# A quantised feed-forward: who rounds the inner tiles and makes the diagonals

## The edit

ScalarE makes both sets of diagonals and scales and rounds the inner tiles (after the GELUs of the next group, ahead of the evictions). Its normalising of the input, before in one piece ahead of the second normalising, goes tile by tile behind each GELU. Four semaphores are new; TensorE waits for the diagonals where it needs them.

```diff
--- before.py
+++ after.py
@@ -2181,7 +2181,7 @@
         loads = [(w1, "w1"), (w2, "w2"), (ln1_w, "ln1_w"), (ln1_b, "ln1_b"), (b1, "b1"), (ln2_w, "ln2_w"),
                  (ln2_b, "ln2_b"), (b2, "b2")]
         ones = sb("ones", [P, P])
-        minus_round = sb("minus_round", [P, 1])
+        minus_round, plus_round = sb("minus_round", [P, 1]), sb("plus_round", [P, 1])
         absum, w_mean, w_scale, w_back = (sb(n, [P, 2]) for n in ("absum", "w_mean", "w_scale", "w_back"))
         pad = sb("pad", [P, 1])
         mv2 = sb("mv2", [P, NT, 2])
@@ -2204,6 +2204,8 @@
         vstep, coef_ready, xn_ready = sem("vstep"), sem("coef_ready"), sem("xn_ready")
         q1_ready, q1_turned, q1T_ready = sem("q1_ready"), sem("q1_turned"), sem("q1T_ready")
         h_ps, g_ready, root_ready, gn_ready = sem("h_ps"), sem("g_ready"), sem("root_ready"), sem("gn_ready")
+        scale1_ready, scale2_ready, diag1_ready, diag2_ready = (sem("scale1_ready"), sem("scale2_ready"), sem("diag1_ready"),
+                                                                sem("diag2_ready"))
         q2_ready, q2_turned, q2T_ready = sem("q2_ready"), sem("q2_turned"), sem("q2T_ready")
         o_ps, x_done = sem("o_ps"), sem("x_done")
         NLOAD = 16 * len(loads)
@@ -2221,27 +2223,35 @@
         def _(pool):
             nc.gpsimd.memset(ones[:, :], 1.0).then_inc(const_ready, 1)
             nc.gpsimd.memset(minus_round[:, :], -ROUND).then_inc(const_ready, 1)
-            pool.wait_ge(const_ready, 2)
+            nc.gpsimd.memset(plus_round[:, :], ROUND).then_inc(const_ready, 1)
+            pool.wait_ge(const_ready, 3)
 
         @block.scalar
         def _(act):
-            act.wait_ge(const_ready, 2)
+            act.wait_ge(const_ready, 3)
             act.wait_ge(coef_ready, 1)
 
-            def normalized(i):
-
-                after(act, q1_turned, i * PAIRS)
+            def normalized(i, t):
+
+                if t == 0:
+                    after(act, q1_turned, i * PAIRS)
+                n = i * LT + t
+                nc.scalar.activation(h1[:, t, :], X[:, n, :], ACT.Identity, bias=shift[:, n:n + 1],
+                                     scale=r1[:, n:n + 1]).then_inc(xn_ready, 1)
+
+            def diagonals(dst, inv):
+
                 for t in range(LT):
-                    n = i * LT + t
-                    ins = nc.scalar.activation(h1[:, t, :], X[:, n, :], ACT.Identity, bias=shift[:, n:n + 1],
-                                               scale=r1[:, n:n + 1])
-                ins.then_inc(xn_ready, 1)
+                    ins = nc.scalar.activation(dst[:, t, :], ident[:, :], ACT.Identity, scale=inv[:, t:t + 1])
+                return ins
 
             def first_layer(i):
 
+                act.wait_ge(scale1_ready, i + 1)
+                after(act, h_ps, i * LT)
+                diagonals(diag1, inv1).then_inc(diag1_ready, 1)
                 for h in range(PAIRS):
                     act.wait_ge(q1_turned, i * PAIRS + h + 1)
-                    after(act, h_ps, i * LT)
                     nc.scalar.activation(q1T[:, :, 2 * h * P:2 * (h + 1) * P], ps_q[:, :, :], ACT.Identity,
                                          bias=minus_round[:, 0:1]).then_inc(q1T_ready, 1)
                 if i > 1:
@@ -2250,6 +2260,17 @@
                     act.wait_ge(h_ps, i * LT + t + 1)
                     nc.scalar.activation(g[i % 2][:, t, :], ps_h[t % 2][:, :], ACT.Gelu,
                                          scale=f1[i % 2][:, t:t + 1]).then_inc(g_ready, 1)
+                    if i + 1 < ITER:
+                        normalized(i + 1, t)
+
+            def rounded(i):
+
+                act.wait_ge(scale2_ready, i + 1)
+                for t in range(LT):
+                    nc.scalar.activation(g[i % 2][:, t, :], g[i % 2][:, t, :], ACT.Identity, bias=plus_round[:, 0:1],
+                                         scale=a2[:, t:t + 1]).then_inc(q2_ready, 1)
+                after(act, o_ps, i * PAIRS)
+                diagonals(diag2, inv2).then_inc(diag2_ready, 1)
 
             def second_norm(i):
 
@@ -2267,14 +2288,14 @@
                         nc.scalar.activation(q2T[:, t, h * HALF:(h + 1) * HALF, :], ps_q2[h][:, :, :], ACT.Identity,
                                              bias=minus_round[:, 0:1]).then_inc(q2T_ready, 1)
 
-            normalized(0)
+            for t in range(LT):
+                normalized(0, t)
             first_layer(0)
             for i in range(ITER):
-                if i + 1 < ITER:
-                    normalized(i + 1)
                 second_norm(i)
                 if i + 1 < ITER:
                     first_layer(i + 1)
+                rounded(i)
                 second_turned(i)
 
         @block.vector
@@ -2289,7 +2310,7 @@
                                                    op0=ALU.mult, op1=ALU.mult))
             nc.vector.memset(pad[:, :], 0.0).then_inc(coef_ready, 1)
             dve.wait_ge(loaded, NLOAD)
-            dve.wait_ge(const_ready, 2)
+            dve.wait_ge(const_ready, 3)
             for k, w in enumerate((w1, w2)):
                 ch.link(nc.vector.tensor_reduce(absum[:, k:k + 1], w[:, :, :], AX.XY, ALU.add, apply_absolute_value=True))
             nc.vector.memset(pad[:, :], 0.0).then_inc(summed, 1)
@@ -2302,7 +2323,7 @@
                 ch.link(nc.vector.tensor_scalar(w[:, :, :], w[:, :, :], ROUND, -1.0, ALU.subtract, ALU.max))
                 nc.vector.tensor_scalar(q[:, :, :], w[:, :, :], 1.0, None, ALU.min).then_inc(w_ready, 1)
 
-            def quant_scale(src, a, f, inv, diag, w):
+            def quant_scale(src, a, f, inv, w):
 
                 ch.link(nc.vector.tensor_reduce(amax[:, :], src, AX.X, ALU.max, apply_absolute_value=True))
                 ch.link(nc.vector.tensor_scalar(amax[:, :], amax[:, :], EPS, None, ALU.max))
@@ -2310,16 +2331,15 @@
                 ch.link(nc.vector.tensor_scalar(f[:, :], amax[:, :], w_back[:, w:w + 1], 1.0 / 127.0, ALU.mult, ALU.mult))
                 ch.mark(nc.vector.tensor_scalar(a[:, :], rec[:, :], 127.0, None, ALU.mult))
                 ch.link(nc.vector.reciprocal(inv[:, :], f[:, :]))
-                for t in range(LT):
-                    nc.vector.tensor_scalar(diag[:, t, :], ident[:, :], inv[:, t:t + 1], None, ALU.mult)
 
             def round_input(i):
 
-                dve.wait_ge(xn_ready, i + 1)
+                dve.wait_ge(xn_ready, (i + 1) * LT)
                 ch.link(nc.vector.tensor_tensor(h1[:, :, :], h1[:, :, :], over(ln1_w, LT), ALU.mult))
                 ch.link(nc.vector.tensor_tensor(h1[:, :, :], h1[:, :, :], over(ln1_b, LT), ALU.add))
-                after(dve, h_ps, i * LT)
-                quant_scale(h1[:, :, :], a1, f1[i % 2], inv1, diag1, 0)
+                after(dve, diag1_ready, i)
+                quant_scale(h1[:, :, :], a1, f1[i % 2], inv1, 0)
+                nc.vector.memset(pad[:, :], 0.0).then_inc(scale1_ready, 1)
                 for t in range(LT):
                     ins = nc.vector.tensor_scalar(h1[:, t, :], h1[:, t, :], a1[:, t:t + 1], ROUND, ALU.mult, ALU.add)
                     if t % 2:
@@ -2350,11 +2370,9 @@
                 for t in range(LT):
                     (ch.mark if t < LT - 1 else ch.link)(
                         nc.vector.tensor_tensor(v[:, t, :], v[:, t, :], ln2_b[:, :], ALU.add))
-                after(dve, o_ps, i * PAIRS)
-                quant_scale(v[:, :, :], a2, f2[i % 2], inv2, diag2, 1)
-                for t in range(LT):
-                    nc.vector.tensor_scalar(v[:, t, :], v[:, t, :], a2[:, t:t + 1], ROUND, ALU.mult,
-                                            ALU.add).then_inc(q2_ready, 1)
+                after(dve, diag2_ready, i)
+                quant_scale(v[:, :, :], a2, f2[i % 2], inv2, 1)
+                nc.vector.memset(pad[:, :], 0.0).then_inc(scale2_ready, 1)
 
             def add_out(i, h):
 
@@ -2396,6 +2414,7 @@
                             mm = nc.tensor.transpose(ps_q[:, c, t * P:(t + 1) * P], h1[:, 2 * h + t, c * P:(c + 1) * P],
                                                      ident[:, :])
                     mm.then_inc(q1_turned, 1)
+                pe.wait_ge(diag1_ready, i + 1)
                 for t in range(LT):
                     pe.wait_ge(q1T_ready, i * PAIRS + t // 2 + 1)
                     after(pe, g_ready, i * LT + t - 1)
@@ -2420,6 +2439,7 @@
 
             def second_layer(i):
 
+                pe.wait_ge(diag2_ready, i + 1)
                 for h in range(PAIRS):
                     after(pe, x_done, i * PAIRS + h)
                     for t in range(2):
```

## What the kernel has to compute

```python
def act_quant_fake(x):
    scale = 127.0 / jnp.clip(jnp.max(jnp.abs(x), axis=-1, keepdims=True), EPS, None)
    return jnp.clip(jnp.round(x * scale), -128.0, 127.0) / scale
...
h = layernorm(x, ln1_w, ln1_b)
h = bitlinear(h, w1, b1)
h = jax.nn.gelu(h, approximate=False)
h = layernorm(h, ln2_w, ln2_b)
out = bitlinear(h, w2, b2)
```

## The kernel as it stood

| | |
|---|---|
| median of 3 runs | 3480.41 us (3462.2 to 3494.49) |
| the profiled execution | 3472.03 us |
| its span | 3469.8 us |
| VectorE busy, whole span | 2347.0 us (68%) |
| ScalarE busy, whole span | 1664.6 us (48%) |
| TensorE busy, whole span | 2919.1 us (84%) |
| first to last GELU of the stage | from 1420.3 to 1656.9 us |

### Profiler output for the unedited kernel

How to read it: one execution, slowest core, us unless ns; L and a number is a source line. 1 busy time by engine, 2 the same in 40 slices (tenths; PEclk the granted TensorE clock), 3 DMA queues, 4 the chain that set the end, 5 groups by cost and what they waited for, 6 DMA issues and landing times. The chain is left out here.

```text
span 3469.8 us, 60158 instructions
## 1 busy us (share of the span) xinstructions
PE 2919.1 (84%) x21554; PEld 2098.7 (60%) x21563; DVE 2347.0 (68%) x5371; ACT 1664.6 (48%) x3106; POOL 1140.9 (33%) x772
## 2 busy tenths in 40 slices
PE   5888888888779997477589999999889978987997
PEld 3666666666556775244355555555456756876987
DVE  5999999999963444799756666666334435653665
ACT  3666667667642342345324455555434435642332
POOL 2888888888830000000000000000000002234666
PEclk9989999999987998788869999999878988967999
DMA  3212121212110001000110111111011230034553
GB/s 126 98 49 98 49 97 49 97 49 97 49 65 21 16 13 36 18 0 1 36 19 11 21 21 21 21 21 21 6 64 31 52 54 17 1 150 172 187 196 126
DMA packets 59716, 197.31 MB, mean 57 GB/s; under 512 B 12607, under 2 KB 36927, under 8 KB 49511
## 3 DMA queue, kind: packets, MB, share of 16 engines
q1 hardware_dynamic: 54215, 179.91, 16.3%
q0 software_dynamic: 5280, 14.44, 1.1%
HBM read 153.46 MB, written 15.36 MB: 49 GB/s over the span
## 5 line engine op out<-in xcount | busy, mean ns | idle before, releaser
L360 POOL TENSOR_TENSOR mamba_u<-mamba_dtx,mamba_bc 128x1024 f32<-128x1024 f32 x256 | 598.5, 2362 | 144.2 <-PE mamba_ps_y L623 144.1
L446 ACT ACTIVATE mamba_ps_decay<-mamba_dt,mamba_a 128x256 f32<-128x256 f32 x1024 | 426.2, 463 | 218.6 <-DVE mamba_hc L533 153.0
L524 DVE TENSOR_TENSOR_SCAN mamba_ps_decay<-mamba_ps_decay,mamba_u 128x1024 f32<-128x1024 f32 x192 | 439.3, 2288 | 11.1 <-POOL mamba_u L360 11.1
L1778 ACT ACTIVATE self_prob<-self_ps_t 128x1024 f32<-128x1024 f32 x256 | 255.1, 1023 | 199.8 <-DVE self_ps_t L1887 169.5
L2005 PE MATMUL self_ps_s<-self_qk 16*128 16x256 f32 x1968 | 297.3, 422 | 56.4 <-DVE self_top L1876 48.3
L2031 PE MATMUL self_ps_t<-self_qk 20*128 20x256 f32 x2048 | 302.1, 416 | 1.8 <-ACT self_prob L1778 1.8
L1876 DVE CUSTOM_DVE_ANT_0 self_sums<-self_ps_s,self_bias 128x256 f32<-128x256 f32 x492 | 179.3, 421 | 154.6 <-PE self_ps_s L2005 140.8
L1310 DVE TENSOR_REDUCE cross_top<-cross_ps_s 128x8 f32<-128x960 f32 x128 | 148.2, 1158 | 192.7 <-PE cross_ps_s L1441 192.7
L1716 POOL TENSOR_TENSOR self_ao<-self_part 128x512 f32<-128x512 f32 x16 | 20.4, 1277 | 778.2 <-DVE self_part L1904 778.2
L2005 PEld LDWEIGHTS self_ps_s<-self_qk 16*128 16x128 f32 x1968 | 177.9, 195 | 151.9 <-DVE self_top L1876 93.8
L533 DVE TENSOR_TENSOR mamba_hc<-mamba_ps_decay,mamba_bc 128x1024 f32<-128x1024 f32 x192 | 235.1, 1224 | 9.9 <-DVE mamba_ps_decay L524 2.6
(11 more groups left out here) (423 smaller groups left out, 6351.2 us busy)
## 6 DMA issues: line engine op xcount, KB each, us to landing
mamba_bc<-mamba_rows SPq DMA_DIRECT2D x32, 2048.0 KB, 9.5
dealt<-in_moe_w_dram SPq DMA_DIRECT2D x39, 1024.0 KB
self_qk<-self_stage SPq DMA_DIRECT2D x128, 96.0 KB, 3.8
cross_q<-cross_q SPq DMA_DIRECT2D x32, 224.0 KB, 3.0
experts_got<-rows SPq DMA_DIRECT2D x39, 128.5 KB, 2.3
X<-in_x_dram SPq DMA_DIRECT2D x4, 1024.0 KB, 8.7
cross_q<-cross_topT SPq DMA_DIRECT2D x256, 2.0 KB
scratch<-X SPq DMA_DIRECT2D x16, 256.0 KB, 6.8
```

The costliest lines, as they stand in the source:

```text
L360: nc.gpsimd.tensor_tensor(u[:, g % NU, :, :], dtx[k][:, m:m + 1, :].broadcast_to([P, Q, N]), bc[k][:, Q * q:Q * (q + 1), :], ALU.mult).the ...
L446: ins = nc.scalar.activation(decay_of(g)[:, s, :], dt[k][:, m, :], ACT.Exp, scale=a[:, m, Q * q + s:Q * q + s + 1])
L524: nc.vector.tensor_tensor_scan(flat(h_of(g)), flat(decay_of(g)[:, :, :]), flat(u[:, g % NU, :, :]), 0.0, ALU.mult, ALU.add).then_inc(h_rea ...
L1778: nc.scalar.activation(prob[n % RING][:, 2 - 2 * e:4 - 2 * e, :, :].rearrange("p j a n -> p j (a n)"), ps_t[1 - e][:, :, :], ACT.Exp).then ...
```

## Forecast, written ahead of the run

VectorE paced the feed-forward, but ScalarE's work ahead of the evictions would make it wait: a group takes 33.83 + 3.95 - 0.8 + 0.4, about 37.4 us. Seven distances +25, tail +4, start -1 us give 3508 us, range 3480 to 3535.

## Measured

The kernel now needs 0.76% more time.

The changed kernel takes 3501.8 us (median of 20 runs, 3486.1 to 3525.61), the kernel before 3475.37 us (20 runs, 3459.22 to 3494.49). The ratio is 1.0076, with a 95% interval of 1.0053 to 1.0100: 26 us slower.

A forecast was written before the change was run, and what follows sets the result against it.

The forecast's parts named there:

- VectorE bounds the stage before, and would be relieved of about 4.2 us a group: Feed-forward: VectorE hardly idles in a 33.83 us group; moving inner rounding and both sets of diagonals saves an estimated 4.2 us.
- The first eviction moves from 2.55 us to 6.5 us after the reciprocal: ScalarE, after the second quantisation's reciprocal: 0.3 us, rounding 4.6 us and diagonals 1.6 us come before the first eviction.
- a lag of 0.4 us: ScalarE: a last normalising after the last GELU may hold it 0.4 us more in each group.
- The diagonals were put at 1.6 us for four: ScalarE, ahead of the first eviction: four diagonals of 128 elements, estimated at 1.6 us from 0.591 us per 256-element tile.
- The evictions and the second layer behind them keep their 8.90 us: From first eviction to addition of the output: still 8.90 us, so the addition comes at 15.4 us instead of 11.45 us.
- VectorE stands over 7 us at the addition: VectorE at the addition of the output: done with its statistics at 8 us, it waits over 7 us.
- What follows on VectorE loses only the first diagonals, 0.8 us of 22.38: VectorE, from the addition to the next reciprocal: 22.38 us before, less 0.8 us for the first diagonals.
- Seven distances of +3.55 us give +25 us: Feed-forward: a group grows from 33.83 to about 37.4 us, which over seven distances between reciprocals gives +25 us.
- the tail +4 us: End of the feed-forward, outside the seven distances between reciprocals: 4 us longer.
- the start -1 us: Beginning of the feed-forward, outside the seven distances between reciprocals: 1 us shorter.
- The other side: Feed-forward: evictions and second layer run packed, VectorE's wait vanishes, 34 us saved, 3446 us; faster by over 1% got 6%.

## Afterwards

### Why the prediction was right, and which terms were off

The prediction was 3508 us, 28 us or 0.8% over the kernel before, with 58% for a change within 1%; measured were 3501.8 us, 26 us or 0.76% over it. The range given, 3480 to 3535 us, was wide: its lower end is no change at all. So the sum's terms say more on whether the mechanism was right than the range does, and two of them were right in part by luck.

**The main cause of the measured outcome.** The four rounding passes of the inner tiles stand on ScalarE ahead of the first eviction of their transposes. The first half of TensorE's second layer, which follows those evictions, ends 15.85 us after the reciprocal of the second quantisation instead of 11.20, and VectorE, 4.1 us lighter in work, stands 7.8 us at the addition of its output, which starts at 15.89 us instead of 11.45. With the rounding put back on VectorE and all else of the change kept, a group (from one such reciprocal to the next) fell from 37.5 to 32.26 us, below the 33.83 us of the kernel before, and the ratio to that kernel was 0.9937. With the rounding alone on ScalarE a group took 37.54 us. With all of the change kept and only VectorE's order altered, so that it rounds the next group's input before that addition, it took 34.0 us: most of what was lost was that wait (about 1 us of this gain goes with a first layer that ran at full granted clock there). And with the same work on ScalarE, but each tile's evictions directly behind the next tile's rounding, it took 34.15 us: that order gives back 3.35 of the 3.67 us lost, some 2.3 by closer packing and 1.0 by a start of the rounding that came sooner as the first layer ran faster. What still keeps that kernel from 32.26 us is ScalarE's own serial time, 10.4 us from the first rounding to the last eviction, behind which VectorE still waits 4.46 us.

Point by point:

- *VectorE bounds the stage before, and would be relieved of about 4.2 us a group.* It was: 37.50 us less the wait of 7.79 us is 29.7 us of work, 4.1 us under 33.83 us.
- *The first eviction moves from 2.55 us to 6.5 us after the reciprocal, and to 6.9 us with a lag of 0.4 us.* Measured 7.03 us. This was partly luck: the sum held because two terms were off against each other. The diagonals were put at 1.6 us for four, from the 0.591 us of a tile of 256 elements, and took 1.17 us up to the first eviction. The start of the rounding was put at 0.7 us after the reciprocal (0.3 and the lag of 0.4), and was 1.33 us. The last normalising held ScalarE 0.49 us of it; the rest is the last GELU, which came later: TensorE ran the first layer at a granted clock of 0.56 in the stretch ahead of the first GELU, against 0.74 in the group of the kernel before that the sum was taken from. "ScalarE: Activation LUTs", in the Trainium skill, section "What ACT_TABLE_LOAD costs", would have sized the diagonals better: 280 ns and 0.833 ns for each of 128 elements is 387 ns, and operations that follow each other overlap by 93 ns, by which four end after an estimated 1.27 us; the trace agrees, with 1.27 us for the row of four (from start of the first to end of the last).
- *The evictions and the second layer behind them keep their 8.90 us.* The addition came 8.86 us after the first eviction, but this too was partly luck. In the kernel before VectorE waited for nothing at that addition, so its 8.90 us were VectorE's own arrival. The evictions and the first half of the second layer were done 8.65 us after the first eviction there, at a granted clock of 0.81, and within 7.6 to 7.7 us in three other groups of the same trace, at 1.00. In the changed kernel, at 0.70, they took 8.82 us.
- *VectorE stands over 7 us at the addition.* 7.79 us.
- *What follows on VectorE loses only the first diagonals, 0.8 us of 22.38.* It took 21.61 us.
- *Seven distances of +3.55 us give +25 us, the tail +4 us, the start -1 us.* From the first to the last reciprocal of the second quantisation 258.24 us instead of 233.43, +24.8 (single distances grew by 2.7 to 4.2 us); the tail 18.93 us instead of 15.06, +3.9; the start 42.02 us instead of 43.37, -1.4. Together +27.3 us.
- *The other side, that the evictions run packed and VectorE's wait vanishes (3446 us).* They didn't run packed: from the first to the end of the last ScalarE took 7.0 us (1531.87 to 1538.90) against 6.8 us before. Only two buffers take the transposes, so TensorE transposes one half tile for each eviction, and all but the first tile's transposes lay undone while ScalarE rounded, though the next tiles were already rounded one by one. No run gave the transposes more buffers, so what packing could have won is not shown.

### What to carry to other kernels

Before moving work from the engine that is never idle to one that is idle half of the time, look at which side of the receiving engine's next hand-over it lands on: 5.7 us of work ahead of an eviction that two other engines depend on gave the busy engine a wait of 7.8 us, against 4.1 us saved. If it has to stand there, cut it into pieces and put the downstream work that is ready between them; here that kernel lost 0.3 us a group instead of 3.67, without one operation less. Or give the waiting engine other work ahead of its wait: that alone brought a group from 37.5 to 34.0 us. And judge the parts of such a change one by one: the diagonals and the normalising, moved by themselves, made the stage 10.4 us shorter, and the rounding with them turned that into 27.3 us more. Last, take a time between two rows for a path only if the later row shows a wait: 8.90 us from eviction to addition looked like one, and was the arrival of an engine that waited for nothing.

### What the runs showed of the hardware

TensorE's clock took part in the lag of ScalarE. From the first transpose of a group's input to its first GELU the work is the same in the kernel before, the changed one and the one with rounding and evictions by turns; the pause of TensorE ahead of it is 2.24 and 2.23 us in the last two. The first GELU came late all the same: the way to it took 7.71 us in the changed kernel (1509.28 to 1516.99), 6.40 us with rounding and evictions by turns (1544.49 to 1550.89), and 6.52 us before (1540.14 to 1546.66). The stretches of before, changed and by turns (stretch, its length, busy us and instructions of PE, PEld, DVE, ACT and POOL, granted clock, share of DMA, GB/s):

```profile
1540.10:1546.60 6.50, 5.37 (x16) 2.71 (x18) 6.47 (x9) 1.37 (x2) 0.00 (x0) 0.74 0.00 0
```

```profile
1509.20:1517.00 7.80, 6.86 (x17) 3.44 (x18) 7.77 (x11) 2.15 (x6) 0.00 (x0) 0.56 0.00 0
```

```profile
1544.40:1551.00 6.60, 5.43 (x16) 3.02 (x18) 6.57 (x10) 2.27 (x6) 0.00 (x0) 0.74 0.00 0
```

The granted clock is a mean of its two levels, 1.2 and 2.4 GHz: 0.74 of full speed before and by turns, 0.56 in the changed kernel, where by that mean all but an eighth of the stretch ran at 1.2 GHz. That is 1.2 to 1.3 us later for the first GELU, about 1 us of it found again in the start of the rounding.

The low clock is not the change's own. In the six groups in the middle of the stage of the kernel before, the way took 6.52 us in three (0.74) and 7.27 to 7.57 us in three (0.56 to 0.59), and all six distances are 33.82 or 33.83 us, as VectorE's own work sets the pace there. A stretch of one of the latter:

```profile
1607.80:1615.30 7.50, 6.41 (x16) 3.54 (x18) 7.47 (x10) 1.45 (x3) 0.00 (x0) 0.58 0.00 0
```

In the changed kernel the rounding waits for the last GELU, so the clock shows: in one group the first layer ran at full clock, its first GELU came after 4.83 us, the next rounding started 0.33 us after the reciprocal, and the distance was 36.51 us instead of 37.50. What one stretch gains another can lose, though. With the normalising back in one piece two groups also rounded from 0.33 us on and still took 37.08 and 37.30 us, as the way from first eviction to addition then took 9.4 and 9.65 us, at a granted clock of 0.65 and 0.63. And with the rounding back on VectorE two first layers took 7.61 and 7.70 us to their first GELU, at 0.56, and every distance but the last was still 32.26 or 32.27 us. So in these runs the low clock of the first layer costs time only where ScalarE rounds behind the GELUs.

"TensorE: Matmul & The Clock Gate", in the Trainium skill, section "What's actually happening", has the clock gate follow how busy TensorE has been of late. The trace agrees in one stretch: while ScalarE rounded and began the diagonals, TensorE was busy for 1.97 of 5.8 us, at a granted clock of 0.58 (1526.0 to 1531.8). It does not settle what lowers the clock in the first layer. Directly ahead of it the changed kernel and the one with rounding and evictions by turns are alike, with full clock in both:

```profile
1503.20:1509.20 6.00, 2.88 (x20) 2.17 (x20) 5.76 (x14) 3.17 (x5) 0.00 (x0) 1.00 0.00 0
```

```profile
1538.40:1544.40 6.00, 2.88 (x21) 2.17 (x20) 5.74 (x14) 3.21 (x5) 0.00 (x0) 1.00 0.01 1
```

Whether the pause during the rounding lowers it, or where the work and the changes of the clock fall against each other in time, no run here separates.
